# Leaf stage of a cross-attention and tree-FFN kernel: x turned by DMA transposes, its split on GpSimd, other PSUM banks and another order

**Trace summary.** How to read it: one execution, slowest core, us unless ns; L and a number is a source line. 1 busy time by engine, 2 the same in 40 slices (tenths; PEclk the granted TensorE clock), 3 DMA queues, 4 the chain that set the end, 5 groups by cost and what they waited for, 6 DMA issues and landing times.

```text
span 501.4 us, 14578 instructions
## 1 busy us (share of the span) xinstructions
PE 437.0 (87%) x4986; PEld 340.4 (68%) x4986; DVE 400.7 (80%) x946; ACT 300.6 (60%) x558; POOL 185.7 (37%) x342
## 2 busy tenths in 40 slices
PE   4659776889999999999999999989786889888884
PEld 4247664678787888878888788865544567666651
DVE  0827563699999999999999998997448899899974
ACT  1523673477777676776777777655254766665640
POOL 3362363334645556454464655222112111221200
PEclk9879879899999999999999999988998999999999
DMA  8996789867465545675646545631000121121123
GB/s 241 375 206 163 200 225 280 183 156 148 115 154 127 135 128 136 125 140 117 148 115 165 117 127 145 131 107 27 17 1 1 42 86 46 80 84 72 57 84 125
DMA packets 101792, 64.31 MB, mean 128 GB/s; under 512 B 74925, under 2 KB 91309, under 8 KB 100860
## 3 DMA queue, kind: packets, MB, share of 16 engines
q1 hardware_dynamic: 99544, 55.96, 44.0%
q10 hardware_dynamic: 2212, 7.87, 4.9%
HBM read 29.89 MB, written 17.09 MB: 94 GB/s over the span
## 4 chain that ended last, share of the span: by engine, by line
PE 60%; DVE 16%; DMA 9%; issue 6%; ACT 3%; SPq 3%; POOL 1%; DVEq 0%; ACTq 0%; POOLq 0%
PE bank L528 14%; PE bank L504 14%; PE bank L477 8%; PE bank L489 6%; PE bank L665 5%; PE bank L635 4%; DMA wk_f<-q_rows 3%; PE bank L464 3%; DVE wv_f L1007 3%; DMA q_rows<-qh 2%; DVE wk_f L981 2%; DMA wq_f<-in_W_Q 2%; DVE st L966 2%; PE bank L621 2%; ACT ks L1170 1%
## 5 line engine op out<-in xcount | busy, mean ns | idle before, releaser
L504 PE MATMUL bank<-xT,wq_s 128*128 128x128 f16 x1536 | 105.0, 225 | 0.0
L528 PE MATMUL bank<-wo_s,v_room 128*128 128x512 f16 x384 | 94.8, 384 | 3.2 <-DMA v_room<-cxh 2.5
L504 PEld LDWEIGHTS bank<-xT,wq_s 128*128 128x128 f16 x1536 | 96.3, 101 | 0.6 <-issue 0.3
L1094 ACT ACTIVATE pT<-bank 103x384 f16<-103x384 f32 x128 | 62.7, 490 | 54.6 <-PE bank L477 54.2
L1260 POOL TENSOR_TENSOR cxh<-cx,cxh 128x256 f16<-128x256 f32 x64 | 43.0, 672 | 132.8 <-ACT cxh L1100 132.8
L477 PE MATMUL bank<-ident,pr 128*103 128x128 f32 x384 | 73.5, 302 | 10.4 <-ACT pr L1088 9.0
L1088 ACT ACTIVATE pr<-df,dq 128x308 f32<-128x308 f32 x128 | 70.1, 547 | 20.4 <-DVE df L830 19.9
L822 DVE TENSOR_REDUCE mx<-bank 128x4 f32<-128x308 f32 x128 | 60.6, 474 | 26.3 <-PE bank L464 25.1
L836 DVE TENSOR_TENSOR pT<-bank,pT 103x384 f16<-103x384 f32 x128 | 70.1, 548 | 13.4 <-ACT pT L1094 13.3
L830 DVE TENSOR_TENSOR df<-bank,mx 128x308 f32<-128x308 f32 x128 | 60.2, 470 | 4.2
L489 PE MATMUL bank<-vd,pT 103*128 103x66 f16 x1152 | 57.3, 196 | 2.5 <-issue 2.5
(11 more groups left out here) (110 smaller groups left out, 711.2 us busy)
## 6 DMA issues: line engine op xcount, KB each, us to landing
wk_f<-q_rows SPq DMA_DIRECT2D x96, 128.0 KB, 2.5
q_rows<-qh SPq DMA_DIRECT2D x32, 256.0 KB, 2.3
out_x<-wk_f SPq DMA_DIRECT2D x15, 512.0 KB, 2.6
xs<-in_x ACTq DMA_DIRECT2D x6, 1024.0 KB, 6.1
wk_f<-in_W_K SPq DMA_DIRECT2D x4, 256.0 KB, 5.5
wq_f<-in_W_Q SPq DMA_DIRECT2D x1, 1024.0 KB, 8.6
xs<-in_x SPq DMA_DIRECT2D x2, 512.0 KB, 8.6
wv_f<-in_W_V SPq DMA_DIRECT2D x1, 1024.0 KB, 9.8
```

The source lines that it names most:

```text
L504: mm = nc.tensor.matmul(q_bank[:, m * P:(m + 1) * P], wq_s[:, w, k, m * P:(m + 1) * P], xT[:, par, at:at + P], start=False, stop=(n == 2 a ...
L528: mm = nc.tensor.matmul(out_bank, cxT[par][:, at:at + P], wo_s[:, w, k, :], start=(k == a == w == 0), stop=(k == KC - 1 and w == 1))
L1094: nc.scalar.activation(pT[0:CR, g % 2, 0, :], pT_bank(g % 2), ACT.Copy).then_inc(pTh_done, 1)
```

**Starting point.**

| what | value |
| --- | --- |
| measured time, median of three | 513.13 us |
| the profiled execution's own time | 503.32 us |
| its span, and mean granted TensorE clock | 501.4 us, 0.966 |
| busy in 380 to 480 us (100 us): PE / DVE / ACT / POOL | 87.43 / 87.83 / 63.70 / 16.85 us |
| busy in 350 to 380 us (30 us): PE / DVE / ACT / POOL | 23.41 / 15.89 / 12.14 / 4.28 us |
| DMA share and rate, 380 to 480 us | 0.16, 64 GB/s |
| one pair, TensorE: logits / leaf transposes / x transposes / mix | 2.78 / 0.60 / 1.04 / 2.76 us |
| one pair, ScalarE: tanh / two factor copies / leaf high half / two normalises / x high half | 0.69 / 1.1 / 0.59 / 1.5 / 1.02 us |
| one pair, VectorE: tree / two results / two statistics / leaf low half / aggregate | 2.5 / 1.4 / 1.3 / 0.7 / 0.24 us |

**Reference program.**

```python
x = x + xattn(layernorm(x), ctx, ctx, ...)      # x: (2, 2048, 512) f32, ctx: (2, 77, 512), 16 heads of 32
x = x + ffn(layernorm(x), ...)

def ffn(x, Wq, routers, leaf_keys, leaf_values, Wout_w, Wout_b):
    q = einsum('btd,ed->bte', x, Wq)
    gate = sigmoid(q_flat @ routers.T)           # (4096, 255)
    lp = ones((4096, 256))                       # leaf probabilities of a tree of depth 8
    for level in range(8):
        n = 2 ** level
        g = gate[:, n - 1:2 * n - 1]
        f = stack([1 - g, g], -1)                # broadcast over the leaves below
        lp = lp * f
    ret = lp @ leaf_values                       # (4096, 256) @ (256, 512)
    return einsum('btd,ed->bte', ret, Wout_w) + Wout_b
```

**Change tried.** x of a pair is split before it is turned: ScalarE makes the high half from the normalised `xn` (128x512 per tile, SBUF), GpSimd the low half, and one DMA transpose per tile turns both. GpSimd waits until the tree of pair j is complete before it splits pair j+2. The transposes of x on TensorE and the low half on VectorE are gone. The factors are made ahead of the leaves' high half on ScalarE. Logits move to banks 0 and 1; the mix alternates between banks 4, 5 and 2, 3. Pair 0 is normalised in iteration NT-2 of stage A, pair 1 in NT-1 and NT; the second product of the leaf values is made in NT-1; the last context goes through a DMA transpose as the others do, and its projection moves into `body_b(1)`.

```diff
@@ names and banks
+        xb = wq_s[:].rearrange("p w c n -> p (w c n)").rearrange("p (j t a n) -> p j t a n", j=2, t=2, a=2)
...
-        def mix_bank(p):
-            return 0 if isinstance(p, int) and p == NP - 2 else 4
+        def mix_bank(par):
+            return 4 if par == 0 else 2
+        def turned_b(p, par):
+            return 16 * (p - par) + 32
@@ SyncE
+            def turn_pair(p, par, t):
+                wait(sp, b_xlow, 2 * p + t + 1)
+                sp.sem_inc(xb_go, 1)
+                sp.dma_start_transpose(xT_b[par][:, t].rearrange("p a n -> p (a n)").rearrange("p (c t) -> p c t", t=P),
+                                       xb[:, par, t].rearrange("p a n -> p (a n)")).then_inc(xTb_in[par], 16)
+
+            sp.wait_ge(q_mm, NT)
+            for t in range(2):
+                turn_pair(0, 0, t)
+            turn_ctx(NT - 2, 0)
+            sp.wait_ge(s_mm, NG * NT)
+            turn_pair(1, 1, 0)
+            turn_pair(1, 1, 1)
+            turn_ctx(NT - 1, 1)
             def body(j, par, q):
+                if has_b(j, 2):
+                    wait(sp, lg_mm, j + 1)
+                    sp.sem_inc(xb_go, 1)
+                    for t in range(2):
+                        turn_pair(j + 2, par, t)
@@ TensorE
                 if isinstance(i, int) and i == NT:
-                    b_x_T(0)
-                    project(i - 2, 0, [0, 1, 2, 3])
-                    probs_T(i - 1, 3)
-                    pv(i - 1, 2, b_before)
-                    b_logits(0, 0, [0])
-                    pv(i - 1, 3, b_before)
-                    b_logits(0, 0, [1])
-                    pe.wait_ge(cx_done, 2 * NT)
-                    leaf_values(1, [0, 1])
-                    pe.wait_ge(lv_copied, 1)
-                    ctx_T(i - 1, 0)
-                    ctx_T(i - 1, 1)
-                    project(i - 1, 1, [0, 1, 2, 3])
-                    b_x_T(1)
-                    leaf_values(1, [2, 3])
+                    pv(i - 1, 2, b_before)
+                    b_logits(0, 0)
+                    probs_T(i - 1, 3)
+                    project(i - 2, 0, [0, 1])
+                    pv(i - 1, 3, b_before)
+                    project(i - 2, 0, [2, 3])
                     return
...
-                    if g in (1, 2) and isinstance(i, int) and i == NT - 1:
-                        if g == 1:
+                    if g < 2 and isinstance(i, int) and i in (NT - 2, NT - 1):
+                        if i == NT - 2:
                             pe.wait_ge(ql_done, NT)
-                        leaf_values(0, range(2 * g - 2, 2 * g))
+                        else:
+                            pe.wait_ge(lv_copied, 1)
+                        leaf_values(i - NT + 2, range(2 * g, 2 * g + 2))
...
             def body_b(j, par, q):
                 if has_b(j, 0):
                     b_logits(j, par)
                 if isinstance(j, int) and j == 1:
-                    pe.wait_ge(x2_done, NT)
+                    pe.wait_ge(pTl_done, NG * NT)
                     max_rows(5, LV_, max_room(5))
+                    project(NT - 1, 1, [0, 1])
+                    max_to_all(5, LV_, max_room(5))
+                    project(NT - 1, 1, [2, 3])
                 if has_b(j, -1):
                     b_leaf_T(j - 1, 1 - par)
-                if has_b(j, 1):
-                    b_x_T(j + 1)
-                if isinstance(j, int) and j == 1:
-                    max_to_all(5, LV_, max_room(5))
                 if has_b(j, -2):
                     b_mix(j - 2, par)
@@ VectorE
-            def b_x_low(p, par):
-                wait(dve, b_xTh, p + 1)
-                nc.vector.tensor_tensor(xT_b[par][:, :, 1, :], bank[:, 0:2, :], xT_b[par][:, :, 0, :], ALU.subtract).then_inc(b_xTl, 1)
...
             def body_b(j, par, q):
-                if has_b(j, 1):
-                    b_x_low(j + 1, 1 - par)
                 if has_b(j, 0):
                     b_leaves(j, par)
-                if isinstance(j, int) and j == 0:
-                    residual(NT - 1)
-                    leaf_values_max()
-                if has_b(j, -2):
-                    b_result(j - 2, par, q - 1)
+                if isinstance(j, int) and j == 1:
+                    leaf_values_scale()
+                if has_b(j, -1):
+                    b_leaf_low(j - 1, 1 - par)
                 if has_b(j, 3):
                     b_statistics(j + 3)
-                if has_b(j, -1):
-                    b_leaf_low(j - 1, 1 - par, j + 3 if has_b(j, 3) else None)
+                if has_b(j, -2):
+                    b_result(j - 2, par, q - 1, 0, j + 3 if has_b(j, 3) else None)
                 if has_b(j, 3):
                     b_aggregate(j + 3)
+                if has_b(j, -2):
+                    b_result(j - 2, par, q - 1, 1)
                 if isinstance(j, int) and j == 1:
-                    leaf_values_split()
+                    residual(NT - 1)
+                    leaf_values_low()
@@ ScalarE
-            def b_x_high(p, par):
-                wait(act, b_xT_mm, p + 1)
-                wait(act, lg_mm, p - 1)
-                nc.scalar.activation(xT_b[par][:, :, 0, :], bank[:, 0:2, :], ACT.Copy).then_inc(b_xTh, 1)
+            def b_x_high(p, t, par):
+                if isinstance(p, int) and p == 0:
+                    act.wait_ge(q_mm, NT)
+                wait(act, b_xn, 2 * p + t + 1)
+                wait(act, xTb_in[par], turned_b(p - 2, par))
+                nc.scalar.activation(xb[:, par, t, 0, :], xn[:, t, :], ACT.Copy).then_inc(b_xhigh, 1)
...
             def body_b(j, par, q):
                 if has_b(j, 0):
                     b_branches(j, par)
+                if has_b(j, 0):
+                    b_factors(j)
                 if has_b(j, -1):
                     b_leaf_high(j - 1, 1 - par)
-                if has_b(j, 1):
-                    b_x_high(j + 1, 1 - par)
-                if has_b(j, 0):
-                    b_factors(j)
-                if has_b(j, 2):
-                    b_x_normalise(j + 2, 0, par)
-                    b_x_normalise(j + 2, 1, par)
...
+                if has_b(j, 2):
+                    for t in range(2):
+                        b_x_normalise(j + 2, t, par)
+                    for t in range(2):
+                        b_x_high(j + 2, t, par)
@@ GpSimd
+            def b_x_low(p, t, par):
+                wait(pool, b_xhigh, 2 * p + t + 1)
+                nc.gpsimd.tensor_tensor(xb[:, par, t, 1, :], xn[:, t, :], xb[:, par, t, 0, :], ALU.subtract).then_inc(b_xlow, 1)
+
             def body_b(j, par, q):
+                if has_b(j, 2):
+                    wait(pool, lvl_done, DEPTH * (j + 1))
+                    b_x_low(j + 2, 0, par)
+                    b_x_low(j + 2, 1, par)
                 if has_b(j, 3):
                     b_rstd_of(j + 3, 1 - par)
```

More of the change, by code:

```diff
@@ L143, in lv_f @@
         def lv_f(m):
-            return fq_f[:, 0:2, D // 2:D] if m == 0 else bank[:, 5, :].rearrange("p (a n) -> p a n", a=2)
+            return fq_f[:, 2 * m:2 * m + 2, D // 2:D]
         def lv_half(h, m):
@@ L258, in iterations_a @@
             body_b(0, 0, 0)
-            body(NT + 1, 1, 1, 1)
         def has(i, *offs):
@@ L373, in moves @@
             def moves(i, par):
-                if has(i, 0, -1) and not (isinstance(i, int) and i == NT):
+                if has(i, 0, -1):
                     turn_ctx(i - 1, 1 - par)
@@ L381, in _ @@
                     moves(2 * j + par, par)
-            for i in range(NT - 4, NT):
+            for i in range(NT - 4, NT - 1):
                 moves(i, i % 2)
-            def body(j, par, q):
+            def turn_pair(p, par, t):
[11 more added lines that the diff above has]
+            turn_ctx(NT - 1, 1)
+            def body(j, par, q):
+                if has_b(j, 2):
[3 more added lines that the diff above has]
+                        turn_pair(j + 2, par, t)
                 if has_b(j, -3):
@@ L507, in q_chunks @@
                     mm.then_inc(q_mm, 1)
[L509 to L516, removed]
             def project(i, par, ks):
                 if ks[0] == 0:
[L520 to L523, removed]
+                    wait(pe, cxT_in[par], turned(i, par))
                     wait(pe, x2_done, i)
@@ L611, in leaf_values, with b_logits @@
                     mm.then_inc(lv_mm, 1)
[L614 to L624, removed]
+            def b_logits(p, par):
                 if isinstance(p, int) and p == 0:
                     pe.wait_ge(lo_set[G_], KC)
[L627 to L630, removed]
+                if isinstance(p, int) and p < 2:
+                    pe.wait_ge(sub_done, NG * NT - 1 + p)
+                wait(pe, xTb_in[par], turned_b(p, par))
                 wait(pe, th_done, p - 1)
-                for t in ts:
+                for t in range(2):
                     for n, (a, w) in enumerate(PASSES):
                         for k in range(KC):
```

(66 more changed lines are left out.)

35 lines of the change are left out of this document (14 added, 21 removed).

**Predicted.** The prediction took VectorE to bound the leaf stage, and a loop over two pairs to bound it afterwards. Savings of 8 + 13 + 1 = 22 us took 513 to 491 us; it predicted 490, 8 times in 10 between 477 and 500.

**After the run.** Faster: a run takes 4.2% less time than it did.

The changed kernel takes 483.19 us (median of four runs, 482.43 to 486.82); the kernel before took 509.48 us on the same chip. Some executions of a kernel take over 1.5% longer than its quickest (here two of the four of the kernel before, 513.13 and 513.50 us, against 505.64 and 505.83); medians are over all runs, and ratios leave these out. The ratio is 0.958, with a 95% interval of 0.952 to 0.965: 4.2% faster, some 21 us. The profiled execution took 482.91 us, its span is 481.1 us.

The account below looks back on a forecast made before the run.

Parts of the forecast that it names:

- 13 us for the transition: Between attention and leaf stage: trees 0, 1 and 2 start near 360, 367 and 376 us, saving some 13 us.
- tree 0 start near 360 us: Start of the leaf stage: with pairs prepared two tiles ahead, tree 0 can start near 360 us instead of 372.50.
- Moving the leaf-value product costs nothing: End of stage A: the weight product moved forward costs nothing extra, as the same work is only done earlier.
- The steady stage was bound by VectorE before, and is not now: Leaf stage: VectorE, busy 88%, bounds 7.48 us a pair; relieved of 1.2 us, it keeps about 6.2 us.
- A pair of 6.9 us, set by a loop over two pairs: Leaf stage: tree, GpSimd splits, DMA transpose, logits, tanh, factors and hand-overs take 13.7 us for two pairs, likely the new limit.
- 8 us in the steady stage: Leaf stage: 0.6 us saved a pair, over 13 pairs 8 us.
- The tail shortens by one us at most: Last pairs of the leaf stage: the tail of about 13 us shortens by one us at most.
- The strongest way to the other side: Leaf stage: slowed splits and queued transposes give 8.3 us a pair, about 514 us, no faster; within 2% had chance 0.09.

**Why the prediction was right.**

The predicted time was 490 us with a range of 477 to 500, the measured 483.19 us. The forecast saving was 22 us, and by the ratio of 0.958 it is 21. The predicted time is 7 us too high all the same, since the 22 us were taken off 513.13 us, while the ratio compares with some 505 us. By the two profiled executions, from a point in stage A that both reach by the same work, 24.9 us are saved. The forecast had 13 us for the transition, 8 for the steady stage and 1 for the tail; measured were 14.5, 5.5 and 2.9, and 2.2 at the end of stage A that are the clock's. So part of the agreement of the sum is luck: two terms were too small and one too large.

**Main cause.** The largest part, 14.5 of 24.9 us, lies in the transition between attention and leaf stage (from the last row maximum of stage A, the attention, to the start of the fourth tree, tree 3; 46.34 us before and 31.87 after). Two things happen there. TensorE has 9.4 us less to do in it: the second leaf-value product (two times 1.88 us) moved into stage A, five groups of x transposes (1.04 us each) and the transpose of the last context (0.61 us) are gone. And its idle time falls by 5.1 us, from 11.4: 5.2 us of it were waits for low halves of x on VectorE, a step that is gone; of the 6.4 us that are left, 5.3 are waits for DMA transposes. Tree 0 alone comes 10.4 us sooner, and the trace shows where that is. In the kernel before, the logits of pair 0 end 11.7 us behind the last row maximum, and tree 0 starts 8.7 us behind them. Two engines stand there with other work at the head of their in-order queues. ScalarE makes the tanh of pair 0 (L1175) behind its copy of the last context's transposes (L1105), and the factors (L1181) behind the high half of pair 1 (L1170). VectorE has the low half of pair 1 (L986) ahead of the tree. All of it waits for TensorE, which works through the second leaf-value product, the context's transposes, a projection and the transposes of pair 1 before ScalarE can go on:

```profile
365.98 0.60 ACT L1105 ACTIVATE v_room<-bank 128x512 f32<-128x512 f32 x1 [0.95 <-PE bank L514]
366.47 0.68 ACT L1175 ACTIVATE kf<-bank,dq 128x510 f32<-128x510 f32 x1
...
370.31 1.02 ACT L1170 ACTIVATE ks<-bank 128x1024 f16<-128x1024 f32 x1 [3.15 <-PE bank L621]
...
371.36 1.23 DVE L986 TENSOR_TENSOR ks<-bank,ks 128x1024 f16<-128x1024 f32 x1 [6.19 <-ACT ks L1170]
```

The 6.19 us are idle time of VectorE, and tree 0 follows at 372.50 us. After the change tree 0 starts at 364.53 us. The order of ScalarE and VectorE is the smaller part: with only the factors and the tree of pair 0 put ahead of the halves of pair 1 in the kernel before, tree 0 came 2.5 us sooner and tree 3 0.9 us, at a clock of 0.92 against 0.96; the tanh still stood behind the copy of the context. The forecast for the transition was 13 us, so the size was right, and so was the part on the moved work; it read tree 2 of the kernel before near 389.5 us, where it starts at 391.39. But it had tree 0 start near 360 us because pair 0 was prepared two tiles ahead, and that preparation is not what holds it. With the logits of pair 0 put last in their iteration of the changed kernel, so that they end 3.7 us later, tree 0 came only 0.7 us later: 1.9 us behind its logits, not 8.7. In the changed kernel VectorE's own queue (context of the last tile, maxima of the leaf values, a residual that ends at 364.5 us) and the factors (ready at 364.49 us) hold tree 0 together. How the 14.5 us divide between the moved product, the moved context and the moved x was not tried.

**Moving the leaf-value product costs nothing.** Right. In the changed kernel the last three tiles of stage A take 28.4 us with both products in them. With one product in them they take 28.4 us as well, in the kernel before with other orders and plain copies for transposes. In the profiled execution of the kernel before they took 30.5 us: there the granted clock was 0.55 from 337 to 343 us, behind idle time of TensorE. That stretch is the 2.2 us by which stage A seems to have gained.

**The steady stage was bound by VectorE before, and is not now.** Right in the main, and the second half is shown. With the split of x back on VectorE and all else as in the changed kernel, a pair took 7.47 us again, as before, though TensorE stayed relieved of 7.8 us in ten pairs; so without the relief of VectorE the rest of the change gives nothing there. But the 7.47 us of the kernel before were not VectorE's work alone, which is 6.8 us a pair. With the leaves' low half ahead of the statistics and the results on VectorE, and x where it was, a pair took 7.27 us. The chain of waits of the kernel before, 420 to 452 us, shows what the old order cost: VectorE makes the leaves' low half (L994) last, and only then TensorE goes on with mix, logits and the transposes of x, whose halves the next tree stands behind:

```profile
426.33 0.70 DVE v_room L994
...
427.15 2.76 PE bank L665 x12
429.92 2.62 PE bank L635 x24
...
432.97 0.89 PE bank L621 x8
...
433.88 1.03 ACT ks L1170
```

**A pair of 6.9 us, set by a loop over two pairs.** The size was right, 6.92 us measured, and so was the kind, a chain and not an engine: with each DMA transpose replaced by a plain copy (2.3 us to landing instead of 3.3, and two issues in 1.59 us instead of 2.67) a pair took 6.43 us with the same engine work. The terms were not right one by one. The sum had two splits of GpSimd and 0.4 us of issue. In the chain only one split of 1.16 us stands, and behind it the issue of the first transpose, which occupies SyncE's queue 1.24 us and covers the second split; then come 3.1 to 3.4 us of landing. 2.3 + 0.4 became 1.2 + 1.2, and the errors cancelled. And one chain was missing. It runs over three pairs, from the tree of pair j through the statistics and rstd of pair j+3. The chain of waits of the changed kernel, 435 to 456 us:

```profile
435.00 0.18 DVE wv_f L987
...
438.29 1.20 DVE st L957 x2
...
441.29 0.69 POOL bv_room L1283
...
444.19 0.62 ACT wq_s L1150
...
444.95 1.17 POOL wq_s L1291
...
446.19 1.24 SPq L392
...
447.62 3.15 DMA ks<-wq_s
450.82 2.81 PE bank L627 x24
...
455.55 0.18 DVE wv_f L987
```

20.55 us for three pairs, 6.85 a pair: it is as long as the other (13.98 for two). So shortening one of them alone gives little. With the splits freed from the wait for the tree and the high halves made earlier, a pair stayed at 6.93 us, though there the slower tree levels are a reason too. With the leaves' high half put between tanh and factors, which both chains hold, a pair took 6.95 us: that adds 0.3 us to the chain, too little to be told from the variation of a pair (6.86 and 6.92 us with the same code).

**8 us in the steady stage.** The saving of a pair was right (0.6 forecast, 0.55 measured), the count of pairs was not. 13 were counted, but the transition, counted apart, reaches to tree 3, and the last two gain nothing: the last two intervals between trees take 13.05 us before and 13.16 after. Ten pairs gave 5.5 us.

**The tail shortens by one us at most.** Wrong, it shortens by 2.9 us. The forecast gave the tail no working. Before, VectorE made both results of a pair ahead of the next pair's low half of the leaves, so the last mix waited for it. With the low half ahead in the kernel before, and nothing else of the change in the tail, it is 12.46 us, as in the changed kernel (12.39).

**The strongest way to the other side**, splits that slow each other and VectorE down and transposes that queue behind the stores, did not come. A transpose lands in 3.3 us beside the 512 KB stores, 3.1 to 3.2 in stage A. The slowing is real, but the wait of GpSimd for the end of the tree keeps it out. Without this wait the tree's last level took 1.70 us instead of 0.69 where it met a split. By the Trainium skill, page "SBUF — State Buffer", section "SBUF: two separate sides", VectorE and GpSimd share one pair of ports under an exclusive lock, and a VectorE operation with two SBUF inputs falls under it beside a GpSimd operation that reads SBUF. These traces agree: the multiply, with two inputs from SBUF, waited out the split, while the statistics, with one, and the leaves' low half, with one from PSUM, kept their 0.68 us beside it.

**What to carry to other kernels.**

Work that leaves a busy engine pays until the next limit, and here this is a chain through DMA and hand-overs that no table of busy times shows. Write the chain down over as many iterations as it spans, one for each operand that goes round (here the tree over two pairs and the statistics over three), and compare each with the engines' sums. At a change of stage look at what stands at the head of each in-order queue, and at what that in turn waits for: putting two blocks in another order gave 2.5 of the 10.4 us by which the first tree came sooner, and the rest came only with the work ahead of it moved or gone. A small block can be moved into a stage that has a little slack for nothing, and the order in which an engine makes its outputs sets the length of the tail.

**What the runs showed of the hardware.**

- A DMA transpose of 128x1024 f16 from SBUF to SBUF keeps SyncE's queue for 1.24 us and lands 3.1 to 3.3 us after its issue (medians); a plain copy of the same 256 KB lands after 2.3 us. Two transposes in a row keep the queue 2.67 us, two copies 1.59 us.
- GpSimd takes 1158 ns to subtract two 128x512 tiles in SBUF, VectorE 687 ns (measured with the split moved to it), and a VectorE multiply with both inputs in SBUF that starts just behind the GpSimd one takes 1.70 us instead of 0.69.
- The granted TensorE clock was 0.55 on average in 337 to 343 us of the kernel before; six matmuls of the projection took 2.75 us there, and 1.46 us at 350 us. In the changed kernel it was 1.00 from 282 us to the end.
